# First stage of a conditioned transformer layer: eight block products per pair of row tiles become seven

## What was changed

From the second batch on, two row tiles of a batch form a 2 x 2 block problem with the two halves of the 1024 inner rows, and W2 is cut in four blocks of 512 x 512. Seven products of block sums replace eight (the Winograd form of Strassen's scheme). Three combinations of W2's blocks and one that replaces a block after the first batch are made once, by VectorE and ScalarE with a share on GpSimd, and stay in SBUF in high and low parts. For each pair, VectorE makes four sums of x blocks, and each of the seven left operands gets its high part on ScalarE and its low part on VectorE in a ring of eight slots. A product is 4 x 3 matmuls of 512 columns into one PSUM bank; some banks hold two products. ScalarE copies three results out of PSUM, and VectorE adds the rest in four additions. The bias enters through a matmul with four rows (two for a pair, eight for batch 0) and no longer through VectorE's addition. The scaling of x moves from VectorE to ScalarE. The addition of x, on GpSimd before, becomes a DMA that loads x and accumulates into the tile in SBUF, after the tile was stored to DRAM and scored; the output's store follows it. The top-64 search runs for six batches at once and then for the last two.

```diff
+PAIRS = 2 * (BATCH - 1)
+PRODUCTS = 7
+PARTS = PRODUCTS * PAIRS
...
+        def quarter(Q, side, half):
+            b, p = Q // 2 + 1, Q % 2
+            home = x_groups[GROUP_HOME[b][half]].rearrange("p (k n) -> p k n", k=4)
+            j = 2 * p + side
+            return home[:, :, j * P:(j + 1) * P]
+        def part_source(Q, i):
+            return (s1, quarter(Q, 1, 0), quarter(Q, 0, 0), quarter(Q, 0, 1), quarter(Q, 1, 1), s4, s1)[i]
+        def part_slot(n):
+            return parts[:, (n + 6) % SLOTS]
+        def z_tile(s):
+            return z_pairs[(s // 2) % 2][:, (s % 2) * D:(s % 2) * D + D]
...
+            def store(s):
+                b, j = tile_of(s)
+                sp.wait_ge(d_x[s % 4], 16 * (s // 4) + 16)
+                sp.dma_start(out[bass.ds((b * TT + j) * P, P), :], z_tile(s)).then_inc(d_out[s % 4], 16)
...
+            def bias(b, sel, start, stop):
+                return nc.tensor.matmul(bank(b), bias_sel[:, sel, :], bias_r, start=start, stop=stop, skip_group_check=True)
...
+            PRODUCT_W = (W_T1, W_T3, W_B11, W_B21, W_BT, W_B22, W_T2)
+            def product(Pn, i):
+                c = 3 * (Pn % 2)
+                b = (c, c + 1, c + 2, 6, c + 1, c, c + 2)[i]
+                first = i < 4
+                pe.wait_ge(x_lo, KC + PRODUCTS * Pn + i + 1)
+                if Pn == 0 and i in (0, 1, 4, 6):
+                    pe.wait_ge(t_lo, {0: 2, 1: 4, 4: 8, 6: 6}[i])
+                if i == 0:
+                    if Pn == 0:
+                        pe.wait_ge(y_relu, 1)
+                    elif Pn == 1:
+                        pe.wait_ge(y_relu, 3)
+                    else:
+                        pe.wait_ge(y_part, 4 * (Pn - 2) + 3)
+                if i == 2:
+                    if Pn == 0:
+                        pe.wait_ge(y_relu, 2)
+                    elif Pn > 1:
+                        pe.wait_ge(y_part, 4 * (Pn - 2) + 4)
+                if i == 3:
+                    if Pn == 0:
+                        pe.wait_ge(y_relu, TT)
+                    else:
+                        pe.wait_ge(y_copy, 3 * (Pn - 1) + 2)
+                if i == 4:
+                    pe.wait_ge(y_part, 4 * Pn + 1)
+                if i == 6:
+                    pe.wait_ge(y_part, 4 * Pn + 2)
+                if i == 0:
+                    bias(b, 1, True, False)
+                if i == 2:
+                    bias(b, 0, True, False)
+                part = part_slot(PRODUCTS * Pn + i)
+                wt = PRODUCT_W[i]
+                for k in range(4):
+                    last = three(bank(b), (part[:, k, 0, :], part[:, k, 1, :]), (wt[:, k, 0, :], wt[:, k, 1, :]),
+                                 k == 0 and i in (1, 3), k == 3)
+                last.then_inc(x_used, 1)
...
+            def x_mods(b, kcs):
                 for kc in kcs:
+                    act.wait_ge(x_mean, 2 * (b - 1) + kc // 4 + 1)
+                    nc.scalar.activation(x_chunk(b, kc), x_chunk(b, kc), ACT.Identity, bias=vs[:, b % 2, kc:kc + 1],
+                                         scale=qe[:, kc, b:b + 1]).then_inc(x_mod, 1)
...
+            def part_hi(Q, i):
+                n = PRODUCTS * Q + i
+                act.wait_ge(x_mod, KC * (Q // 2 + 2))
+                if i in (0, 1, 5, 6):
+                    act.wait_ge(x_mix, 4 * Q + {0: 1, 1: 2, 6: 3, 5: 4}[i])
+                if n < SLOTS:
+                    act.wait_ge(y_mm, n // 2 + 1)
+                else:
+                    act.wait_ge(x_used, n - SLOTS + 1)
+                nc.scalar.activation(part_slot(n)[:, :, 0, :], part_source(Q, i), ACT.Copy).then_inc(x_hi, 1)
+            def combo_hi(t, dst, src):
+                act.wait_ge(t_sum, t + 1)
+                nc.scalar.activation(dst, src, ACT.Copy).then_inc(t_hi, 1)
...
+            def y_store(s):
+                act.wait_ge(y_relu, s + 1)
+                act.dma_start(y_rows(s), z_tile(s)).then_inc(d_y[s % 4], 16)
+            def first_out(s):
+                act.wait_ge(y_mm, s + 1)
+                if s == 0:
+                    act.wait_ge(t_lo, 4)
+                    act.wait_ge(t_sum, 6)
+                if s == 2:
+                    act.wait_ge(t_sum, 8)
+                nc.scalar.activation(z_tile(s), pair(2 * s), ACT.Relu).then_inc(y_relu, 1)
+                y_store(s)
+            def copy_c(Pn):
+                act.wait_ge(x_used, PRODUCTS * Pn + 2)
+                s = 4 + 2 * Pn
+                for u in (s, s + 1):
+                    act.wait_ge(d_out[u % 4], 16 * (u // 4))
+                nc.scalar.activation(z_tile(s + 1)[:, 512:D], bank(3 * (Pn % 2)), ACT.Copy).then_inc(y_copy, 1)
+            def copy_a(Pn):
+                act.wait_ge(x_used, PRODUCTS * Pn + 4)
+                nc.scalar.activation(z_tile(4 + 2 * Pn)[:, 0:512], bank(6), ACT.Copy).then_inc(y_copy, 1)
+            def copy_b(Pn):
+                act.wait_ge(x_used, PRODUCTS * Pn + 7)
+                b = 3 * (Pn % 2) + 2
+                nc.scalar.activation(z_pairs[Pn % 2][:, 512:1536].rearrange("p (x n) -> p x n", x=2),
+                                     psum[:, b:b + 1, :].broadcast_to([P, 2, 512]), ACT.Copy).then_inc(y_copy, 1)
+            def y_out(Pn):
+                for side in range(2):
+                    s = 4 + 2 * Pn + side
+                    act.wait_ge(y_part, 4 * Pn + 3 + side)
+                    if side == 0:
+                        act.wait_ge(y_part, 4 * Pn + 3)
+                    nc.scalar.activation(z_tile(s), z_tile(s), ACT.Relu).then_inc(y_relu, 1)
+                for side in range(2):
+                    y_store(4 + 2 * Pn + side)
...
+            x_sums(1, range(4))
+            combo_hi(0, W_T1[:, 0:2, 0, :], raw_pair(0, 0))
+            combo_hi(1, W_T1[:, 2:4, 0, :], raw_pair(2, 0))
+            x_sums(1, range(4, KC))
+            combo_hi(2, W_T3[:, 0:2, 0, :], raw_pair(0, 1))
+            x_mods(1, range(4))
+            combo_hi(3, W_T3[:, 2:4, 0, :], raw_pair(2, 1))
+            x_mods(1, range(4, KC))
+            combo_hi(4, W_T2[:, 0:2, 0, :], raw_pair(4, 1))
+            combo_hi(5, W_T2[:, 2:4, 0, :], raw_pair(6, 1))
+            first_out(0)
+            part_hi(0, 0)
+            part_hi(0, 1)
+            first_out(1)
...
+                    if i == 0 and Pn > 0:
+                        copy_b(Pn - 1)
+                    if i == 0 and Pn % 2 == 1 and b + 1 < BATCH:
+                        x_mods(b + 1, range(4, KC))
+                    if Pn < PAIRS - 1:
+                        part_hi(Pn + 1, i)
+                    if i == 1 and Pn > 0:
+                        y_out(Pn - 1)
+                    if i == 2:
+                        copy_c(Pn)
+                    if i == 4:
+                        copy_a(Pn)
...
-            def x_plus_y(b, j):
-                t = b * TT + j
-                pool.wait_ge(y_relu, t + 1)
-                pool.wait_ge(d_x[j], 16 * b + 16)
-                nc.gpsimd.tensor_tensor(xrow[:, j, :], xrow[:, j, :], y[:, j % 2, :], ALU.add).then_inc(out_row, 1)
+            def x_plus_y(s):
+                b, j = tile_of(s)
+                pool.wait_ge(y_score, s + 1)
+                pool.wait_ge(d_y[s % 4], 16 * (s // 4) + 16)
+                pool.dma_start(z_tile(s), x_rows[bass.ds((b * TT + j) * P, P), :], accum_op=ALU.add).then_inc(d_x[s % 4], 16)
...
+            def x_means(b, h):
+                dve.wait_ge(x_sum, KC * b + 4 * h + 4)
+                cols = slice(4 * h, 4 * h + 4)
+                nc.vector.tensor_tensor(vs[:, b % 2, cols], vs[:, b % 2, cols],
+                                        qe[:, cols, b:b + 1].rearrange("p k a -> p (k a)"), ALU.mult).then_inc(x_mean, 1)
+            def sum_s1(Q):
+                dve.wait_ge(x_mod, KC * (Q // 2 + 2))
+                after(dve, x_lo, KC + PRODUCTS * Q)
+                nc.vector.tensor_tensor(s1, quarter(Q, 1, 0), quarter(Q, 1, 1), ALU.add).then_inc(x_mix, 1)
+            def sum_s3(Q):
+                dve.wait_ge(x_mix, 4 * Q + 1)
+                nc.vector.tensor_tensor(quarter(Q, 1, 0), quarter(Q, 0, 0), quarter(Q, 1, 0), ALU.subtract).then_inc(x_mix, 1)
+            def sum_s2(Q):
+                dve.wait_ge(x_lo, KC + PRODUCTS * Q + 1)
+                nc.vector.tensor_tensor(s1, s1, quarter(Q, 0, 0), ALU.subtract).then_inc(x_mix, 1)
+            def sum_s4(Q):
+                dve.wait_ge(x_mix, 4 * Q + 3)
+                nc.vector.tensor_tensor(s4, quarter(Q, 0, 1), s1, ALU.subtract).then_inc(x_mix, 1)
+            def part_lo(Q, i):
+                n = PRODUCTS * Q + i
+                dve.wait_ge(x_hi, KC + n + 1)
+                part = part_slot(n)
+                nc.vector.tensor_tensor(part[:, :, 1, :], part_source(Q, i), as_f32(part[:, :, 0, :]),
+                                        ALU.subtract).then_inc(x_lo, 1)
+            def y_v(Pn):
+                dve.wait_ge(y_copy, 3 * Pn + 1)
+                z = z_tile(5 + 2 * Pn)[:, 512:D]
```

(193 more changed lines are left out.)

687 lines of the change are left out of this document (392 added, 295 removed).

## The computation

```python
def cond(v, q, W3, b3, W2, b2):          # v: 8 x 512 x 1024, q: 8 x 512
    q_emb = relu(q @ W3 + b3)
    v_sum = sum(v, axis=1, keepdims=True)
    x = (n * v + v_sum) * q_emb[:, None, :]
    return relu(x @ W2 + b2)             # W2: 1024 x 1024

def ffn(hidden_states, ...):             # D = 1024, I = 4096
    scores = einsum('btd,d->bt', hidden_states, w_router)
    idx = sort(top_k(scores, 64))        # 64 rows of each batch
    # the 512 routed rows: RMS norm, q/k/v, rope, causal attention over all 512, wo,
    # RMS norm, silu(h2 @ w_gate) * (h2 @ w_up) @ w_down, gated mix with the rows before
    return hidden_states.at[b, idx].set(gated)

out = x + ffn(cond(x, cond_1024, ...), ...)
```

## The kernel as it stood

| what | value |
|---|---|
| time, median of 3 runs (lowest to highest) | 1269.66 us (1269.54 to 1270.24) |
| time of the profiled execution | 1269.73 us |
| span of the profiled execution | 1267.4 us |
| busy TensorE (PE) | 1234.5 us, 97% |
| busy VectorE (DVE) | 886.1 us, 70% |
| busy ScalarE (ACT) | 506.8 us, 40% |
| busy GpSimd (POOL) | 462.6 us, 36% |
| HBM read, written | 126.08 MB, 37.75 MB |

### Its profile

How to read it: one execution, slowest core, us unless ns; L and a number is a source line. 1 busy time by engine, 2 the same in 40 slices (tenths; PEclk the granted TensorE clock), 3 DMA queues, 4 the chain that set the end, 5 groups by cost and what they waited for, 6 DMA issues and landing times.

```text
span 1267.4 us, 18880 instructions
## 1 busy us (share of the span) xinstructions
PE 1234.5 (97%) x6960; PEld 1076.1 (85%) x6960; DVE 886.1 (70%) x1117; ACT 506.8 (40%) x823; POOL 462.6 (36%) x202
## 2 busy tenths in 40 slices
PE   7989999999999999999989999999999999999997
PEld 6868888888887888888868879999999999888886
DVE  3686875866758477777784569999888888444442
ACT  3443333232233144544453245555455555422220
POOL 3333333233348243343444442232222223544442
PEclk9999999999999999999999999999999999999999
DMA  8576465565644111111113243315233240342331
GB/s 279 190 234 216 169 199 199 175 209 198 234 174 168 54 54 64 50 50 66 50 50 117 100 166 133 134 67 200 81 120 118 83 157 11 115 155 95 99 99 66
DMA packets 50127, 164.72 MB, mean 130 GB/s; under 512 B 5392, under 2 KB 5520, under 8 KB 50064
## 3 DMA queue, kind: packets, MB, share of 16 engines
q1 hardware_dynamic: 41856, 133.96, 30.7%
q10 hardware_dynamic: 5712, 20.97, 4.1%
q0 software_dynamic: 2496, 8.91, 2.1%
HBM read 126.08 MB, written 37.75 MB: 129 GB/s over the span
## 4 chain that ended last, share of the span: by engine, by line
PE 84%; DVE 10%; issue 3%; ACT 2%; DMA 0%; POOL 0%; SPq 0%; DVEq 0%; POOLq 0%; ACTq 0%
PE psum L432 28%; PE psum L433 27%; PE psum L434 27%; PE psum L595 1%; DVE plain L1546 1%; DVE split L1775 1%; DVE split L1574 1%; DVE plain L1558 1%; ACT split L982 1%; DVE plain L1386 0%; DVE plain L1427 0%; DVE plain L1406 0%; DVE split L1391 0%; DVE small L1425 0%; DVE split L1697 0%
## 5 line engine op out<-in xcount | busy, mean ns | idle before, releaser
L432 PE MATMUL psum<-split 128*128 128x512 f32 (+3 forms) x1936 | 660.8, 341 | 14.5 <-DVE plain L1406 4.8
L434 PE MATMUL psum<-split 128*128 128x512 f32 (+3 forms) x1936 | 649.9, 336 | 0.0
L433 PE MATMUL psum<-split 128*128 128x512 f32 (+3 forms) x1936 | 649.8, 336 | 0.0
L432 PEld LDWEIGHTS psum<-split 128*128 128x128 f32 x1936 | 368.5, 190 | 62.3 <-issue 10.6
L434 PEld LDWEIGHTS psum<-split 128*128 128x128 f32 x1936 | 368.6, 190 | 37.5
L433 PEld LDWEIGHTS psum<-split 128*128 128x128 f32 x1936 | 369.1, 191 | 33.1
L1230 POOL TENSOR_TENSOR split<-plain,split 128x1024 fp32r<-128x1024 f32 x60 | 148.3, 2481 | 109.7 <-ACT split L857 61.4
L1237 POOL TENSOR_TENSOR plain<-plain 128x1024 f32<-128x1024 f32 x32 | 109.0, 3407 | 214.5 <-ACT plain L878 206.9
L1345 POOL TENSOR_TENSOR split<-ffn_raw,split 128x1024 fp32r<-128x1024 f32 x30 | 76.0, 2533 | 233.8 <-ACT split L1131 233.8
L1813 DVE TENSOR_TENSOR m_parts<-plain,m_parts 128x512 fp32r<-128x512 f32 x32 | 68.7, 2154 | 84.6 <-ACT m_parts L1160 84.6
L1355 POOL TENSOR_TENSOR split<-down_raw,split 128x1024 fp32r<-128x1024 f32 x32 | 77.8, 2432 | 87.0 <-ACT split L1169 87.0
(11 more groups left out here) (135 smaller groups left out, 1290.1 us busy)
## 6 DMA issues: line engine op xcount, KB each, us to landing
plain<-wstream SPq DMA_DIRECT2D x60, 512.0 KB, 3.5
ffn_raw<-wstream SPq DMA_DIRECT2D x30, 1024.0 KB, 6.6
plain<-x_t SPq DMA_DIRECT2D x64, 256.0 KB, 2.7
plain<-x_rows SPq DMA_DIRECT2D x32, 512.0 KB, 5.3
out<-plain SPq DMA_DIRECT2D x32, 512.0 KB, 4.1
down_raw<-wstream SPq DMA_DIRECT2D x32, 512.0 KB, 3.4
y_middle<-plain ACTq DMA_DIRECT2D x16, 512.0 KB, 2.8
y_first<-plain ACTq DMA_DIRECT2D x8, 512.0 KB, 5.9
```

The lines of the kernel that those rows point to most:

```text
L432: nc.tensor.matmul(out_ap, w_hl[0], x_hl[0], start=start, stop=False, skip_group_check=True)
L433: nc.tensor.matmul(out_ap, w_hl[0], x_hl[1], start=False, stop=False, skip_group_check=True)
L434: return nc.tensor.matmul(out_ap, w_hl[1], x_hl[0], start=False, stop=stop, skip_group_check=True)
```

## Timing with the edit

The kernel now needs 2.9% more time.

The changed kernel takes 1306.66 us (1305.49 to 1307.94, 4 runs) where the kernel before took 1269.95 us: ratio 1.0289, 95% interval 1.0271 to 1.0307, 36.7 us slower. The forecast was 1246.5 us.

The account below looks back on a forecast made before the run. TensorE was taken to bound the kernel and stay full: 32.4 us saved less 1.9 for first-batch bias, 5.5 at the start and 2 at the end gave 23 us, so 1246.5 us, between 1235 and 1264; faster 0.84.

Parts of the forecast that it names:

- Seven products save 2.3 us a pair: Middle stretch, TensorE: 86 matmuls a pair instead of 96, 19.9 us instead of 22.2; fourteen pairs save 32.4 us.
- Busy time of 13 to 17 us fits in 19.9, so TensorE stays full: Each pair: ScalarE about 15 us, 17 in every second pair, VectorE about 13; both fit in 19.9, ScalarE barely.
- The price of ScalarE: Each pair: seven high parts, four sums, four modulations, copies and two relus, about 15 us; four modulations more every second pair, 17.
- A tile buffer comes free only after score, accumulating load and store: Strongest way to lose: this chain stretches a pair to 22.5 us, 36 us lost, near 1283 us; slower had chance 0.11.
- The end of the stage may lose 2 us: End of the stage: the denser order around the V weights may lose 2 us.
- Two bias matmuls a pair cost 0.23 us each: TensorE: the two bias matmuls count among a pair's 86 at 0.231 us each; the first batch's eight cost 1.9 us.
- The start loses 7.4 us: Before the first product: W2's combinations on VectorE make a wait of 10 us for 4.8, 5.5 lost; first-batch bias matmuls 1.9.

## Looking back

### Why the prediction was wrong

The main cause: TensorE waits where other engines hand over to it. In the changed kernel the waits of the fourteen pairs sum to 42.7 us: 16.8 in the first pair, where the tile buffers are not yet free, 14.3 in the next eleven for one VectorE addition, and 11.6 in the last two for indices and gathered angles. The forecast counted matmuls (32.4 us saved) and said that the other engines, busy 13 to 17 of 19.9 us a pair, would keep TensorE full. That step failed. ScalarE and VectorE are in fact busy 13.8 and 12.8 us a pair in ten middle pairs, no more than priced, and TensorE still waits in each.

Between forecast and measurement lie 60 us. The trace gives 42.7 to waits; about 9 to matmuls at a lower granted clock behind the long ones (the sum of the distances between matmul starts above 0.227 us, less the 0.35 us that an undisturbed pair shows); about 11 to bias matmuls, which take longer than priced, and to the restarts behind waits. Against this, the start lost about 4 us less than forecast. Behind the stage nothing is won or lost: the V product is 2 us shorter than before, and what follows it 2 us longer. The point-by-point account:

- Seven products save 2.3 us a pair. Nearly right in itself. With one VectorE addition moved ahead of a score and a sum, the middle pairs took 20.4 us instead of 20.9 and 22.0, where 19.9 was forecast and 22.2 stood before.
- Busy time of 13 to 17 us fits in 19.9, so TensorE stays full. Wrong. The fifth product needs a bank that ScalarE copies from and VectorE adds from first, and both engines come to it behind relus, stores, scores and sums of other pairs. What they do there begins with the last product of the pair before, so it is a loop, and in the middle pairs it, not a busy sum, sets a pair's length: without the bias matmuls TensorE had 1.3 us less work a pair, and every one of these waits grew by 1.3 us. The kernel took 1314.3 us, 7.6 more, as the matmuls behind the longer waits ran at a lower clock. Moving that one addition gave 10.4 us (1296.2 us). (The price of ScalarE had six modulations a pair on average; the trace has four.)
- A tile buffer comes free only after score, accumulating load and store; this was named as the way to lose, and priced as a longer pair throughout. It struck once: the first pair waits 16.8 us for tiles of batch 0, whose scores, loads and stores start late and together. With x left out that wait is 8.7 us and the kernel takes 1293.9; with a plain load in the same place it takes 1302.3. What stays is VectorE behind GpSimd (scores of 3.4 and 3.2 us instead of 1.2) and ScalarE's copy behind the next pair's parts.
- The end of the stage may lose 2 us. Wrong: the last three pairs take 88.9 us, where three middle pairs take 65.8. In them TensorE waits 14.8 us (3.2 for the addition behind top-64 rounds, 2.2 for indices, 9.4 for angles) at a mean granted clock of 0.92. The routing's small matmuls, about 7.6 us in these pairs, stood in the stage before as well (6.2). Gathering angles earlier gave 2.0 us, which is within the spread of the runs, and taking V's split off GpSimd 3.8: each wait has another just behind it. Which single change would shorten this end was not found.
- Two bias matmuls a pair cost 0.23 us each. Too little: one holds TensorE 0.43 us and the matmul behind it is later by about 0.1; pairs without waits take 20.4 us, 0.5 more than 86 matmuls at 0.231. The first batch also waited 3.2 us for the bias's parts.
- The start loses 7.4 us (5.5 for a wait of 10, and 1.9 for bias). Too much: before, the second batch began at 69.3 us; now the first product's bias matmul starts at 72.8, so 3.5 are lost, by a 3.2 us wait for bias parts, slower bias matmuls and a 3.3 us wait. The two terms overlap: without bias matmuls the wait is 9.9 us, as forecast, and the first product starts no earlier (74.3).

That the waits are the greater part of what the forecast missed is shown by easing four of them together (x's load left out, the addition moved forward, angles gathered earlier, V's split taken off GpSimd): in the trace the waits fell by 28 us and the stage became 33.8 us shorter, and the kernel took 1277.5 us, 29.2 less. The difference between the two is for the most part a first batch that ran at half the clock in that execution. The kernel is still 0.56% above before. Leaving out the bias matmuls as well gave 4.7 us more (1272.8). What the first pair (6.1 us of waiting) and the last pairs keep is named by the trace alone; no run took it away.

Two behaviours of the chip play a part. In the last pair a VectorE pass with two inputs in SBUF took 5.97 us beside two of GpSimd's passes, and 1.2 us when GpSimd had none at work, while additions of 512 columns with one input in PSUM took 0.68 to 0.69 us beside them as elsewhere. This agrees with the Trainium skill (SBUF — State Buffer, "Who interferes with whom"), which says that a VectorE instruction with two SBUF inputs contends with a GpSimd instruction that reads SBUF. And the granted clock averaged 0.61 of 2.4 GHz over the 16.9 us in which TensorE was idle in the first pair, and 0.81 over the 10 us behind it, so between the levels of 1.2 and 2.4 GHz: a wait costs again in the matmuls that follow.

### What to carry to other kernels

A sum of busy times per period bounds a pipeline, but what sets it may be a loop: follow the one value that the bottleneck engine needs back in the same period through each in-order queue, and count everything that stands ahead of it there. When work leaves the bottleneck engine and its waits grow by the same amount, the loop is the limit; then move the instruction it waits for forward before anything else. Price the first and the last period of a reordered stage by themselves, since buffers of the old form are still on their way there.

### What the runs showed of the hardware

- An accumulating DMA from DRAM into SBUF took 1.8 times the DMA engines' time of a plain one: 56.4% against 30.8% of 16 engines over 20 us for the same 2.10 MB. Over ten middle pairs it was 27.3% against 16.0% for 10.49 MB.
- A float32r matmul with four rows of weights and 512 columns, between two products, held TensorE for 0.43 us, where one with 128 rows takes 0.23. Why is not shown.
- Without bias matmuls, each wait of 2.7 to 3.0 us from pair 3 to pair 9, with waits of 1.6 us in the pairs between, was followed by a pair at a granted clock of 0.93 to 0.94, which cost about 1.4 us. In the changed kernel one wait of 2.7 us was followed by such a pair (0.92, 1.6 us), another was not.
- The same first batch, with the same wait of 3.2 us for the bias parts, ran on at a granted clock of 1.00 in the changed kernel's trace and at 0.50 in others (55 to 65 us), so that the first product came some 4 to 6 us later in them. What decides it is not shown.
